# Moving a second shared feed-forward quad behind the expert loop of a routed mixture-of-experts kernel

**Trace summary.** One profiled execution on the slowest core, in us unless ns is written; L12 is line 12 of the kernel. 1 busy time (PEld: TensorE's weight loads), 2 busy tenths in 40 slices (PEclk: granted clock), 3 DMA queues, 4 the chain that ended last, 5 costly groups with the idle time before them and its releaser, 6 DMA issues.

```text
span 146.5 us, 4275 instructions
## 1 busy us (share of the span) xinstructions
PE 134.6 (92%) x1083; PEld 118.9 (81%) x1084; DVE 87.4 (60%) x403; ACT 54.3 (37%) x101; POOL 81.8 (56%) x109
## 2 busy tenths in 40 slices
PE   5999999399999937899999999999999999999991
PEld 5776999235499615899999999999999999999290
DVE  6379699898828540656555555545555555552951
ACT  3215838754882033043322222333333333222500
POOL 5740505187577777877458777755545445555500
PEclk9999999956999999999999999999999999999999
DMA  4999992011111434233223332221222222258451
GB/s 134 328 389 431 425 432 107 0 37 55 44 55 58 132 111 115 76 92 91 80 55 91 91 93 77 76 78 60 72 71 73 60 72 73 52 145 312 142 215 72
DMA packets 12765, 18.94 MB, mean 129 GB/s; under 512 B 2371, under 2 KB 8774, under 8 KB 12496
## 3 DMA queue, kind: packets, MB, share of 16 engines
q1 hardware_dynamic: 9904, 14.25, 29.3%
q0 software_dynamic: 2272, 4.27, 8.6%
q10 hardware_dynamic: 576, 0.27, 0.7%
HBM read 12.86 MB, written 6.38 MB: 131 GB/s over the span
## 4 chain that ended last, share of the span: by engine, by line
PE 78%; DVE 5%; ACTq 4%; DMA 4%; ACT 3%; issue 2%; POOL 2%; SPq 1%; POOLq 0%
PE wide_ps L721 24%; PE bank L709 24%; PE bank L640 11%; PE wide_ps L653 5%; DMA acts_sb<-acts 4%; PE bank L703 3%; PE bank L653 3%; ACTq L314 2%; PE bank L501 2%; DVE x L902 2%; ACTq L313 1%; PE bank L551 1%; PE wide_ps L515 1%; ACT h_sb L795 1%; POOL rstd L433 1%
## 5 line engine op out<-in xcount | busy, mean ns | idle before, releaser
L476 POOL DMA_INDIRECT picked<-y_sb,goes_to x39 | 38.6, 990 | 25.7 <-DVE y_sb L1106 21.4
L842 ACT ACTIVATE hT<-bank 128x512 f32<-128x512 f32 x39 | 23.3, 597 | 54.3 <-PE bank L709 54.3
L721 PE MATMUL wide_ps<-w_sb,hT 128*128 x312 | 41.3, 276 | 0.0
L709 PE MATMUL bank<-xgT,w_blk 128*128 128x128 f32 x312 | 41.2, 275 | 0.0
L454 POOL DMA_INDIRECT routed<-sent,place x32 | 31.9, 996 | 13.4 <-issue 7.6
L721 PEld LDWEIGHTS wide_ps<-w_sb,hT 128*128 128x128 f32 x312 | 38.0, 192 | 0.2
L709 PEld LDWEIGHTS bank<-xgT,w_blk 128*128 128x128 f32 x312 | 37.9, 192 | 0.0
L1106 DVE TENSOR_SCALAR y_sb<-wide_ps,row_gate 128x128 f32 (+1 forms) x39 | 13.7, 351 | 34.6 <-PE wide_ps L721 34.6
L640 PE MATMUL bank<-x2nT,w_sb 128*128 128x512 f32 x32 | 17.9, 701 | 3.1 <-ACT h_sb L795 2.3
L1098 DVE COPY w_blk<-w_sb 128x512 f32 x39 | 17.2, 440 | 0.0
L640 PEld LDWEIGHTS bank<-x2nT,w_sb 128*128 128x128 f32 x32 | 6.2, 221 | 11.4 <-ACT h_sb L795 6.3
(11 more groups left out here) (158 smaller groups left out, 137.9 us busy)
## 6 DMA issues: line engine op xcount, KB each, us to landing
w_sb<-w_cols SPq DMA_DIRECT2D x2, 2048.0 KB, 14.8
xg<-routed SPq DMA_DIRECT2D x39, 66.0 KB
acts_sb<-acts SPq DMA_DIRECT2D x4, 512.0 KB, 6.1
acts_sb<-acts SPq DMA_DIRECT2D x4, 256.0 KB, 6.7
acts_sb<-picked SPq DMA_DIRECT2D x2, 512.0 KB, 4.7
acts_sb<-picked SPq DMA_DIRECT2D x4, 256.0 KB, 3.8
picked<-y_sb,goes_to POOLq DMA_INDIRECT x39
w_sb<-w_cols SPq DMA_DIRECT2D x2, 256.0 KB, 7.3
```

Source lines behind the costliest of these rows:

```text
L476: G.indirect_dma_start(picked, bass.IndirectOffsetOnAxis(goes_to[:, b:b + 1], 0), y_sb[:, b, :], None, bounds_check=2 * T - 1, oob_is_err= ...
L709: last = mm(ps_hT[u][:, c * P:(c + 1) * P], w1_blk[:, u, c * P:(c + 1) * P], xgT[:, u, :], start=True, stop=True)
L721: last = mm(ps_yb[u][:, 0:D], hT[:, u, c * P:(c + 1) * P], w2_sb[:, bass.ds(e, 1), c, :].rearrange("p a d -> p (a d)"), start=(c == 0), st ...
L842: A(hT[:, u, :], ps_hT[u][:], ACT.Silu).then_inc(hT_done, 1)
```

**Old kernel.**

| | us |
|---|---|
| median of 3 runs (147.19 to 147.93) | 147.89 |
| the profiled execution | 148.22 |
| its span in the trace | 146.5 |
| busy in the span: TensorE matmul | 134.6 |
| busy: VectorE | 87.4 |
| busy: GpSimd | 81.8 |
| busy: ScalarE | 54.3 |

**Computes.**

```python
x = x + xattn(layernorm(x), ctx, ctx, w_q, w_k, w_v)          # 32 sequences of 64, causal softmax

def ffn(x):                                                    # called with layernorm(x)
    x_flat = x.reshape(T, D)                                   # T = 2048, D = 128
    shared = silu(x_flat @ shared_w1.T) @ shared_w2.T          # HIDDEN = 512
    gate_logits = x_flat @ gate_w.T                            # 8 experts
    top_k_gates, top_k_idx = jax.lax.top_k(gate_logits, 2)
    top_k_gates = softmax(top_k_gates, axis=1)
    gates = zeros((T, 8)).at[arange(T)[:, None], top_k_idx].set(top_k_gates)
    h = einsum('td,ehd->teh', x_flat, experts_w1)
    expert_out = einsum('teh,edh->ted', silu(h), experts_w2)
    selected = einsum('ted,te->td', expert_out, gates)
    return shared + selected
x = x + ffn(layernorm(x))
```

**Change tried.** The third shared quad (`QUADS - 2`) moves from in front of the loop to behind it, where it is interleaved with the fourth; the fourth's `down` goes by chunk of the hidden width (`down_by_chunk`) instead of by tile. Of `down(0)` the last tile moves behind `rank(1)` and `count()`, and `number_slots` and `tabulate` move up inside `down(1)`. The statistics and the norm of the first group go by quads, on VectorE and GpSimd, and TensorE transposes its tiles one at a time as they come. The load of ScalarE's Silu table moves from before the first `normalise` to behind the first evacuation of the transposed tiles, ahead of `gate_turn(0)`. `fill_tails` reads four row numbers together, then issues four fills on each of its two queues.

```diff
         def fill_tails(eng, k):
+            half = slice(k * NE // 2, (k + 1) * NE // 2)
             eng.wait_ge(tails_known, 1)
-            for e in range(k, NE, 2):
-                r = eng.value_load(tail_row[0:1, e:e + 1], min_val=P, max_val=P + NE * REGION - P)
+            _, rows = nc.values_load_multi_w_load_instructions(tail_row[0:1, half], engines=[eng.engine], min_val=P,
+                                                               max_val=P + NE * REGION - P)
+            for r in rows:
                 eng.dma_start(routed[bass.ds(r, P), :], empty_row[:]).then_inc(tails_done[k], 16)
...
-            tiles = slice(0, GT)
-            pool.wait_ge(var2_known, 1)
-            link(inverse_root(rstd2[:, tiles], mv2[:, tiles, 1]))
-            link(G.tensor_tensor(shift2[:, tiles], mv2[:, tiles, 0], rstd2[:, tiles], ALU.mult))
-            G.tensor_scalar(shift2[:, tiles], shift2[:, tiles], -1.0, None, ALU.mult).then_inc(norm2_known[0], 1)
+            for q in range(QG):
+                tiles = slice(q * QT, (q + 1) * QT)
+                pool.wait_ge(var2_first, q + 1)
+                link(inverse_root(rstd2[:, tiles], mv2[:, tiles, 1]))
+                link(G.tensor_tensor(shift2[:, tiles], mv2[:, tiles, 0], rstd2[:, tiles], ALU.mult))
+                G.tensor_scalar(shift2[:, tiles], shift2[:, tiles], -1.0, None, ALU.mult).then_inc(norm2_known[0], 1)
+                pool.wait_ge(norm2_known[0], q + 1)
...
# transpose_x2n
-                pe.wait_ge(x2n_done, g * GT + (q + 1) * QT)
                 for i in range(QT):
+                    pe.wait_ge(x2n_done, g * GT + q * QT + i + 1)
                     last = nc.tensor.transpose(ps_x2nT[q][:, i * P:(i + 1) * P],
                                                sent[:, g * GT + q * QT + i, 0, 0:D], ident[:])
...
+            def down_by_chunk(n):
+                for c in range(HC):
+                    pe.wait_ge(h_sbuf, HC * n + c + 1)
+                    for i in range(QT):
+                        last = mm(ps_y[n][:, i * D:(i + 1) * D], h_sb[:, n % 2, c, i * P:(i + 1) * P],
+                                  w2_sb[:, NE, c, :], start=(c == 0 and i == 0), stop=(c == HC - 1 and i == QT - 1))
+                last.then_inc(y_psum, 1)
...
             up(1, 0, HC)
-            down(0, 0, QT)
+            down(0, 0, 3)
             rank(1)
             count()
+            down(0, 3, QT)
             transpose_x2n(1, 0)
             transpose_x2n(1, 1)
-            down(1, 0, 2)
+            down(1, 0, 1)
             number_slots()
+            down(1, 1, 2)
+            tabulate()
             down(1, 2, QT)
-            tabulate()
-            up(2, 0, HC)
-            down(2, 0, 2)
...
+            pe.wait_ge(x2nT_done, QUADS)
             turn_rows(0, 0, 0)
             turn_rows(1, 0, 1)
-            down(2, 2, QT)
...
             all_turns(pe, block)
-            up(QUADS - 1, 0, HC)
-            down(QUADS - 1, 0, QT)
+            up(QUADS - 2, 0, HC)
+            up(QUADS - 1, 0, 2)
+            down(QUADS - 2, 0, QT)
+            up(QUADS - 1, 2, HC)
+            down_by_chunk(QUADS - 1)
...
# ScalarE
-            A(table_loaded[:], ident[0:1, 0:1], ACT.Silu)
             act.wait_ge(route_consts, 1)
             normalise(0, 0)
+            evacuate_x2nT(0, 0)
+            A(table_loaded[:], ident[0:1, 0:1], ACT.Silu)
             gate_turn(0)
-            evacuate_x2nT(0, 0)
             normalise(0, 1)
...
             fill_tails(act, 1)
-            hidden(2, 0, HC)
...
             all_turns(act, block_hidden)
+            hidden(QUADS - 2, 0, HC)
             hidden(QUADS - 1, 0, HC)
...
# VectorE
+                for q in range(QG):
+                    statistics(lambda i: x2[:, i, :], mv2, range(q * QT, (q + 1) * QT)).then_inc(var2_first, 1)
...
             stage(0, 0, expert_of(0))
             stage(1, 1, expert_of(1))
-            add_shared(QUADS - 2).then_inc(acc_done, 1)
...
-            link(add_results(0, 3))
-            add_results(1, 3).then_inc(high_added, 1)
+            link(add_results(0, 3, x2))
+            link(add_results(1, 3))
+            add_shared(QUADS - 2, acc).then_inc(high_added, 1)
             add_shared(QUADS - 1, acc).then_inc(high_added, 1)
```

More of the change, by code:

```diff
@@ L253, in build @@
         norm2_known = [sem(f"norm2_known{g}") for g in range(GROUPS)]
+        var2_first = sem("var2_first")
         x2n_done = sem("x2n_done")
@@ L430, in inverse_root @@
             def inverse_root(dst, var):
-                link(G.tensor_scalar(var_eps[:], var, EPS, None, ALU.add))
-                return G.tensor_tensor(dst, var_eps[:], minus_half[:], ALU.pow)
+                n = var.shape[1]
+                link(G.tensor_scalar(var_eps[:, 0:n], var, EPS, None, ALU.add))
+                return G.tensor_tensor(dst, var_eps[:, 0:n], minus_half[:, 0:n], ALU.pow)
             for g in range(GROUPS):
@@ L633, in up @@
                     pe.wait_ge(x2nT_done, q + 1)
-                    if n == QUADS - 1:
+                    if n == QUADS - 2:
                         pe.wait_ge(hT_done, BLOCKS)
@@ L646, in down @@
                 if n == 2:
-                    pe.wait_ge(acc_done, 1)
+                    pe.wait_ge(yb_ready, BLOCKS)
                 elif n == 0:
@@ L716, in block_down @@
                 if isinstance(b, int) and b == 0:
-                    pe.wait_ge(acc_done, QUADS - 1)
+                    pe.wait_ge(acc_done, QUADS - 2)
                 if not (isinstance(turn, int) and turn == 0):
@@ L724, in block_down @@
                 last.then_inc(yb_psum, 1)
+            pe.wait_ge(x2nT_done, QUADS)
             turn_rows(0, 0, 0)
             turn_rows(1, 0, 1)
-            down(2, 2, QT)
+            pe.wait_ge(h_sbuf, HC * (QUADS - 2))
             pe.wait_ge(waits_known, 1)
@@ L779, in normalise @@
             def normalise(g, q):
-                act.wait_ge(norm2_known[g], 1)
+                act.wait_ge(norm2_known[g], 1 if g else q + 1)
                 for i in range(g * GT + q * QT, g * GT + (q + 1) * QT):
@@ L907, in statistics2 @@
                 dve.wait_ge(x2_done, 3 * (g + 1))
-                statistics(lambda i: x2[:, i, :], mv2, range(g * GT, (g + 1) * GT)).then_inc(var2_known, 1)
+                if g:
+                    statistics(lambda i: x2[:, i, :], mv2, range(GT, TILES)).then_inc(var2_known, 1)
+                    return
+                for q in range(QG):
+                    statistics(lambda i: x2[:, i, :], mv2, range(q * QT, (q + 1) * QT)).then_inc(var2_first, 1)
             def norm2(g):
                 tiles = slice(g * GT, (g + 1) * GT)
-                dve.wait_ge(var2_known, g + 1)
+                dve.wait_ge(var2_known, 1)
                 rsqrt(rstd2[:, tiles], mv2[:, tiles, 1], newton[:], ve[:])
@@ L957, in gate_arguments @@
                 link(V.tensor_tensor(dm[:, tiles], dm[:, tiles], low_side[:], ALU.mult))
-                dve.wait_ge(norm2_known[g], 1)
+                dve.wait_ge(norm2_known[g], 1 if g else QG)
                 V.tensor_tensor(dm[:, tiles], dm[:, tiles], rstd2[:, tiles], ALU.mult).then_inc(dm_done, 1)
@@ L1124, in _ @@
             result(BLOCKS - 1, TURNS - 1, U - 1)
-            dve.wait_ge(acc_done, QUADS - 1)
+            dve.wait_ge(acc_done, QUADS - 2)
             dve.wait_ge(waits_known, 1)
```

**Predicted.** The prediction took TensorE to set the end behind the loop and the tail fills to bound its start. The sum 6.7 - 6.2 + 2.5 gave 3.0 us slower, 150.8 us, range 147.4 to 153.2.

**After the run.** The kernel now needs 2.9% more time.

The changed kernel takes 151.86 us (median of 4 runs, 151.14 to 153.24) beside 147.91 us for the kernel before (4 runs); the ratio is 1.029, with a 95% interval of 1.023 to 1.035. The profiled execution took 151.91 us, with a span of 150.1 us in place of 146.5.

What follows compares the result with a forecast made beforehand.

Steps and rivals of the forecast that it cites:

- Longer behind the loop: Behind the loop, a second up and down on TensorE lengthens the stage from last expert block to end by about 6.7 us.
- hidden wait: Behind the loop, interleaving the two quads hides the wait of about 0.65 us for the last hidden chunk.
- An earlier start: In front of the loop, fills, count and the moved quad together let the loop begin 6.2 us earlier.
- packed fills: On ScalarE's queue ahead of the loop, issuing four fills together with row loads packed ahead saves an estimated 1.8 us.
- earlier count: Ahead of the fills, the count comes earlier by a quarter of a down, 1.0 us.
- taking the quad out of the way: Ahead of the first up, the third shared quad cost 3.5 us beyond what data alone would have allowed.
- The cold start: At the loop's start, TensorE's idle gap of some five microseconds drops its clock to half, costing 2.5 us.

**Why the prediction was right, and where it was mis-sized.**

The main cause: behind the loop nothing but TensorE sets the end, while ahead of the loop its work was only part of what the first block waited for, and the change moves one quad of the shared expert, 7 us of TensorE's work, from there to the end. Behind the loop the stretch from the last expert block to VectorE's last addition grew from 8.09 to 14.30 us. Of this 6.21 us the earlier start of the loop gave back 4.48, and the loop itself took 1.91 us longer: 3.6 us in the spans, and 151.86 us instead of 147.91 in the medians. With this quad alone put back in front of the loop, and all else of the change kept, the kernel took 146.82 us; with the quad alone moved, and nothing else changed, 152.15 us.

The direction held, and so did the kind of all three terms, though not their sizes. That the sum, 3.0 us slower, came near is in part luck: all three terms were too large, by 0.5, 1.7 and 0.6 us, and as the second counts the other way the errors partly cancel.

**Longer behind the loop.** Forecast: 6.7 us more, from 7.4 us of added up and down less a hidden wait of 0.65. Measured: 6.21. The direction and the mechanism held. The term was 0.5 us too large, because the two downs take 3.57 and 3.58 us in the chain, where they follow an up without a wait, and not the 3.85 us at which they were priced.

**An earlier start.** Forecast: 6.2 us, as 1.8 from packed fills, 1.0 from an earlier count and 3.5 from taking the quad out of the way (together 6.3). Measured: 4.48. This is the term that was most mis-sized, and the error lies in the fills. They did end 2.03 us earlier on ScalarE's queue (50.92 instead of 52.95): 1.06 us because the first row was read earlier (45.14 instead of 46.20), and 0.97 for the packing, as the four issues took 3.89 us, not the 3.3 counted on, and the row loads ahead of them 0.69 us more than the one load before. But then they were slower to land: from the end of the last issue to the issue of the first rows passed 2.29 us instead of 1.55, so the first rows were issued at 53.21 instead of 54.50, 1.29 us earlier where 2.8 was forecast. From there to the first up it took 3.47 us, not 3.1, and 6.66 before, so taking the quad out of the way gave 3.19. That the rows and not TensorE's list now bind is seen in the idle 5.4 us that TensorE spends waiting for the first rows. In the kernel before it also waited for 2.32 us in this stretch, for hidden chunks of this very quad, which ScalarE took up only behind its four fills (the timeline, with the wait in brackets):

```profile
53.71 1.98 PE L640 MATMUL bank<-x2nT,w_sb 128*128 128x512 f32 x4 [2.32 <-ACT h_sb L795]
```

**The cold start.** Forecast: the idle gap drops TensorE's clock and costs 2.5 us at the start of the loop. Measured: the clock was 0.50 from 54 to past 60 us, and the loop took 76.00 us instead of 74.09, with the difference in its first two block periods, 5.04 us instead of 2.93. Not all of this is the clock. With 4.5 us of identity matmuls put into the gap the clock stayed at 1.00 and the two periods took 3.53 us, so the low clock costs 1.5 us of the 5.04, and 1.9 in a second trace of the changed kernel, where they took 5.41. The step held, 0.6 to 1.0 us smaller than forecast; the 0.6 us by which the two periods are longer than before even at full clock was not explained. The Trainium skill's page "TensorE: Matmul & The Clock Gate", section "Loop structure matters more than you think", describes this pattern, a wait for DMA that leaves the next matmuls cold; the trace agrees, with 1.71 us for the eight matmuls of the second up, where 0.89 us is usual. What the clock costs is not simply to be had back: with the gap filled the loop ended only 0.38 us earlier than in the second trace of the changed kernel, and the times, 151.70 us with the filling and 151.66 without, show no gain.

**What the forecast did not see.** The norm by quads let ScalarE begin the first normalised tiles earlier (24.51 instead of 26.21 us), and that could have helped the count. Instead the table load of ScalarE, which had stood in an idle stretch ahead of those tiles, came to lie between the first evacuation and `gate_turn(0)`, for which VectorE waits: VectorE went on at 30.09 instead of 28.63 us. From the first group's choice to the second's it took 15.49 us, and 13.83 in the kernel before. With the table load and the gates put ahead of the evacuation it took 13.82 us again, and the kernel 150.34 us, though the interval of that time still touches the changed kernel's. The load itself is 1.28 us in the trace; the Trainium skill's page "ScalarE: Activation LUTs", section "What ACT_TABLE_LOAD costs", gives the same figure for the load. That section adds a drain of about 1.38 us to every switch, and of that the trace shows nothing: the load begins 0.01 us behind the ACTIVATE before it, and the next one 0.02 us behind the load.

**Luck in the earlier count, and what stays open.** The count of the rows, on which the fills wait, came 1.22 us earlier (44.79 instead of 46.01 us), near the 1.0 forecast, but not for the reason given. In the kernel before VectorE waited 2.80 us there for TensorE's ranks:

```profile
44.30 0.23 DVE L973 TENSOR_TENSOR rest<-bank,region_start 128x64 f32<-128x64 f32 x1 [2.80 <-PE bank L603]
```

Its trace had a low clock between 29 and 35 us that the trace of the changed kernel has not. With the quad alone moved, all work up to this point is that of the kernel before, but the clock stayed at 1.00, and the same wait was 0.31 us. From the first group's choice to the count it then took 16.83 us, beside 19.33 in the kernel before and 18.11 in the changed kernel. So beside an unchanged front at full clock the other parts of the change that lie ahead of it made the count 1.28 us later, and as far as these traces show, the gain over the kernel before is the clock's. What the norm by quads and the reordered down each do by themselves was not separated, and whether the fills land later because they are packed stays open too.

**What to carry to other kernels.**

Work that stands in front of a loop costs only what the loop would have started earlier without it: find first what else the loop waits for (here two DMA landings, one behind the other), and set that, not the length of the work, against its full length at the end. Work moved out of a wait also leaves its engine idle there, and here TensorE paid for that with its clock, 1.5 to 1.9 us. Before a gain is put down to the change, look whether the clock dipped in one of the two traces only. And when an engine gets its data earlier, look at what was placed in its idle time: here a table load that was free lay on VectorE's path after the change, for 1.67 us.

**What the runs showed of the hardware.**

The same instructions can meet a low clock or not. Up to 49.6 us the changed kernel and the one with its gap filled by 20 matmuls are the same program, and both ran TensorE thinly between 26 and 29 us. The window from 29 to 30 us of the one with the gap filled, which comes first, and of the changed kernel beside it (us, busy of PE, PEld, DVE, ACT and POOL with instructions, granted clock, DMA share, GB/s):

```profile
29.00:30.00 1.00, 1.00 (x2) 0.33 (x1) 0.00 (x0) 0.99 (x3) 0.00 (x0) 0.51 0.00 0
```

```profile
29.00:30.00 1.00, 1.00 (x3) 0.52 (x4) 0.03 (x1) 1.00 (x1) 0.00 (x0) 1.00 0.00 0
```

One ran at 0.51, the other at 1.00. So a dip after a thin stretch, as the kernel before shows it in its trace, need not be there in the next execution, and a difference between two single traces can contain it. After the gap without any matmul ahead of the loop the clock was 0.50 in each of the four profiled executions that had one: 5.4 and 4.7 us long in the two profiles of the changed kernel, 7.2 with the quad alone moved, and 4.6 with the table load moved.

The fills that were issued closer together took longer to land: 2.35 us for the last one in the changed kernel and 2.73 us in its second profile, where the one in the kernel with the move alone, with spaced fills, took 1.60. The issues vary too: the second fill on ScalarE's queue took 1.39 us to issue in the one profile of the changed kernel and 0.34 in the other.
